# Scores of the next attention tile moved behind the turn of a tile's second unit

### Which function is being tuned?

```python
qh = q.reshape(B, Sq, HEADS, hd).transpose(0, 2, 1, 3)     # HEADS = 16, hd = 32
scores = jnp.einsum('bhqd,bhkd->bhqk', qh, kh) / math.sqrt(hd)
scores = jnp.where(causal[None, None], scores, -10000.0)
attn = jax.nn.softmax(scores, axis=-1)
out = jnp.einsum('bhqk,bhkd->bhqd', attn, vh)
# around it: x = x + tanh(g) * layer(layernorm(x))
```

### What was edited?

TensorE issues the scores of the next tile one step earlier: right behind the turn of a tile's second unit (i % 4 == 1) and ahead of the weighted sum of the unit before it, where it was ahead of the turn of the third unit (i % 4 == 2). The load of the kept state into the memory of `w2T` waits in addition for the first weighted sum of the last group.

```diff
@@ sync @@
             sp.wait_ge(s["out_done"], GROUPS * TT)
+
+            sp.wait_ge(s["o_done"], (GROUPS - 1) * UNITS + 1)
             sp.dma_start(kept_x[:, :, :], dram["kept"].rearrange("t p d -> p t d")).then_inc(s["v_in"], 16)
@@ tensor @@
             def step(g, i):
-                if i % 4 == 2 and i + 2 < UNITS:
+                unit_turned(g, i)
+                if i % 4 == 1 and i + 3 < UNITS:
                     scores(g, i // 4 + 1)
-                unit_turned(g, i)
                 if i >= 1:
                     unit_mixed(g, i - 1)
```

### Where does the old version spend its time?

How to read it: one execution, slowest core, us unless ns; L and a number is a source line. 1 busy time by engine, 2 the same in 40 slices (tenths; PEclk the granted TensorE clock), 3 DMA queues, 4 the chain that set the end, 5 groups by cost and what they waited for, 6 DMA issues and landing times. The chain is left out here.

```text
span 1135.2 us, 20252 instructions
## 1 busy us (share of the span) xinstructions
PE 981.2 (86%) x7310; PEld 444.2 (39%) x7340; DVE 857.7 (76%) x1326; ACT 630.9 (56%) x1069; POOL 522.6 (46%) x727
## 2 busy tenths in 40 slices
PE   6698969999998999988889998999888995697983
PEld 3244512222222222233344454445444453454541
DVE  8988879999998799966568845885788647854553
ACT  6699728889888788882224425432443153342440
POOL 4600524767666555015524534454578353442550
PEclk9899969999999899999999989999899987678996
DMA  5030042454445555308120004401079101013438
GB/s 190 10 103 1 29 148 87 131 163 136 138 152 164 142 188 155 104 29 165 52 49 20 21 27 117 98 11 38 33 112 143 49 33 61 1 67 105 131 108 296
DMA packets 91800, 108.02 MB, mean 95 GB/s; under 512 B 16675, under 2 KB 69046, under 8 KB 90678
## 3 DMA queue, kind: packets, MB, share of 16 engines
q1 hardware_dynamic: 72166, 74.70, 23.0%
q0 software_dynamic: 19536, 32.03, 10.7%
HBM read 75.57 MB, written 38.20 MB: 100 GB/s over the span
## 5 line engine op out<-in xcount | busy, mean ns | idle before, releaser
L754 DVE TENSOR_REDUCE maxima<-score_ps 128x2 f32<-128x1024 f32 x256 | 298.3, 1221 | 31.4 <-PE score_ps L792 30.9
L870 ACT ACTIVATE exp<-score_t_ps 128x512 f32<-128x512 f32 x512 | 278.4, 598 | 52.9 <-PE score_t_ps L810 42.6
L835 PE MATMUL mix_ps<-exp,weights_then_stacks 128*32 128x256 f32 x2048 | 174.5, 414 | 10.4 <-ACT mixed L884 10.4
L1272 POOL TENSOR_TENSOR masked<-masked,max 128x512 f32<-128x512 f32 x64 | 66.7, 1042 | 110.3 <-DVE max L1376 110.3
L792 PE MATMUL score_ps<-weights_then_stacks 48*128 48x512 f16 x512 | 103.4, 400 | 10.1 <-DVE maxima L754 6.6
L810 PE MATMUL score_t_ps<-weights_then_stacks 49*128 49x512 f16 x512 | 102.5, 396 | 7.0 <-DMA weights_then_stacks<-maxima_rows 3.6
L835 PEld LDWEIGHTS mix_ps<-exp,weights_then_stacks 128*32 128x32 f32 x2048 | 56.9, 149 | 108.6 <-issue 52.1
L1920 ACT ACTIVATE silu<-bank 128x512 f32<-128x512 f32 x44 | 26.2, 597 | 120.6 <-PE bank L1656 120.6
L400 PE MATMUL nf_acc<-w_step,w_diag 128*128 128x512 bf16 (+1 forms) x264 | 60.6, 383 | 16.5 <-POOL w_diag L271 9.8
L1681 PE MATMUL bank<-w3T,tile_rows 128*128 128x512 bf16 x248 | 69.8, 379 | 0.9 <-issue 0.7
L810 PEld LDWEIGHTS score_t_ps<-weights_then_stacks 49*128 49x128 f16 x512 | 25.5, 93 | 110.7 <-ACT exp L870 80.7
(11 more groups left out here) (243 smaller groups left out, 2013.2 us busy)
## 6 DMA issues: line engine op xcount, KB each, us to landing
weights_then_stacks<-pieces_dram SPq DMA_DIRECT2D x128, 96.0 KB, 2.3
mix_dram<-mixed SPq DMA_DIRECT2D x32, 256.0 KB, 2.4
pieces_dram<-tile_rows POOLq DMA_DIRECT2D x28, 256.0 KB, 2.8
experts<-in_e_w POOLq DMA_DIRECT2D x24, 256.0 KB, 5.5
w1T<-sorted_dram SPq DMA_DIRECT2D x39, 129.0 KB, 2.2
weights_then_stacks<-in_ctx_v SPq DMA_DIRECT2D x16, 256.0 KB, 3.8
experts<-mix_dram SPq DMA_DIRECT2D x4, 1024.0 KB
experts<-inv_sums_dram SPq DMA_DIRECT2D x4, 1024.0 KB
```

The lines of the kernel that those rows point to most:

```text
L754: dve.tensor_reduce(both, sps[s % 2][:, :, :], AX, ALU.max).then_inc(s_used, 1)
L835: ins = pe.matmul(mix_ps[32 * j:32 * j + 2 * R, cols], vt[b % 2][:, t, :, 4 * (g % 2) + j], ex[2 * t + j % 2][:, j // 2, cols], start=(r = ...
L870: act.activation(ex[s][:, a, :], stp[u % BANKS][:, :], ACT.Exp, scale=0.25).then_inc(st_used, 1)
L1272: pool.tensor_tensor(m[:, :, :], m[:, :, :], top[u % 2][:, :].unsqueeze(2).to_broadcast([P, 4, P]), ALU.subtract).then_inc(s["shifted"], 1)
```

### What were the times without the change?

| | |
|---|---|
| time, median of 3 runs (lowest to highest) | 1137.27 us (1136.41 to 1140.7) |
| profiled execution, its own time | 1136.99 us |
| its span | 1135.2 us |
| TensorE matmul busy | 981.2 us, 86% |
| VectorE busy | 857.7 us, 76% |
| ScalarE busy | 630.9 us, 56% |
| GpSimd busy | 522.6 us, 46% |
| TensorE busy from 640 to 700 us | 57.99 of 60 us |
| TensorE busy from 930 to 992 us | 39.16 of 62 us |
| VectorE busy from 930 to 992 us | 47.10 of 62 us |

### What was expected?

The prediction took TensorE to bound the first three groups, and VectorE with the chain from masking to the exponential the last. Its sum, 1137.3 + 2 - 0.6, was put near 1138.5 us, between 1133 and 1143.

### Faster or slower?

The kernel needs nearly the same time, 0.5% more.

The changed kernel takes 1144.17 us (median of 21 runs, 1141.37 to 1156.01), beside 1138.51 us for the kernel before (21 runs, 1135.56 to 1144.44). The ratio is 1.005, with a 95% interval of 1.0033 to 1.0067: slower by about 5.7 us. The profiled execution took 1141.37 us, the shortest of the 21, with a span of 1139.6 us, 4.4 us more than the span of before.

What follows compares the result with a forecast made beforehand.

Steps and rivals of the forecast that it cites:

- 1137.3 + 2 - 0.6: Whole kernel: 1137.3 us, plus 2 for tiles waiting in the first three groups, minus 0.6 gained in the last group.
- The four score banks must be read out first: TensorE's moved scores wait until masks free the banks; 0.2 to 0.8 us lost for a tile in the first three groups.
- The sum: Whole kernel: 1137.3 + 2 - 0.6, near 1138.5 us; chance 0.78 for within 0.5%.
- TensorE has nearly no idle time in the first three groups: There the scores interleave with the next group's feed-forward products, so a wait of TensorE costs time.
- The waits for masks: First three groups: TensorE waits for masks to free score banks, 0.2 to 0.8 us a tile, 1 to 3 over nine.
- The wait of the first group's second tile: Turn of unit 1 ends at 593.42, mask of unit 3 at 594.18: TensorE stands 0.76 us, getting 0.55 back.
- The last group was to gain 0.6 us: Last group: scores start 0.59 us earlier for two tiles; the tile at unit 5 loses about what one gains.
- VectorE as the limit: If VectorE alone set the end, up to 12 us of its waits for scores come off: 1125; faster by over 0.5%: 0.10.
- The way to slower that was named: Three full groups: later turn back delays division, state and next first product, 2 us each: 1144.5; chance of slower 0.12.
- The added wait of the kept-state load: The kept-state load's extra wait costs nothing, being far ahead of its use.

### Why was the prediction wrong?

The main cause of the slow-down is a load that comes too late. In the second of the four groups the keys of the third tile are loaded behind three 1024 KB loads in the same queue and land 25.4 us after their issue. In their old place the scores came 1.4 us after the landing. In the new one TensorE stands for 3.16 us in front of them, 2.7 of it after their bank is free, and then runs at the lower clock for some microseconds; that group's attention went from 67.1 to 73.2 us (in a second trace the wait was 1.59 us and the group took 70.7). With this one tile alone moved in the kernel before, the kernel took 1145.18 us against 1139.36. With it alone put back in the changed kernel it took 1140.9 against 1145.64. With its keys loaded ahead of the three large loads the changed kernel took 1140.24, against 1139.36 of the kernel before; the keys then land in 3.3 us.

- The forecast was 1138.5 us within 1133 to 1143, as no change of note (its terms, 1137.3 + 2 - 0.6, add up to 1138.7); measured were 1144.17 us, 0.5% more than before. The step that failed is "The four score banks must be read out first": it took the banks for all that the moved scores wait for. They also read the keys, and whether those are there 3.7 us sooner was not looked at. The sum therefore has no term for the one place that set the result.
- That TensorE has nearly no idle time in the first three groups was right only in part. In the kernel before it was busy for 61.7 of 67.8 us, 61.6 of 67.1 and 59.9 of 68.8; the stretch from 640 to 700 us that was read for it lies for the most part behind the first group, which ends at 650. At the place that matters it holds: from 728 to 735 us of the kernel before TensorE was busy for 7.00 of 7.00 us, and the wait for the keys was not hidden.
- The waits for masks were forecast at 0.2 to 0.8 us lost for a tile, 1 to 3 us over nine tiles, and that size was right. In the trace they are 5.3 us in six places, of which about half is had back. The first group's 67.4 us, where it had taken 67.8, hide this: before, 5 us of it ran at a clock of 0.70. At an equal clock the moved scores cost 1.3 us in the first group, 0.7 to 0.9 in the second (with the keys out of the way) and some 0.6 in the third. The wait of the first group's second tile, read as 0.76 us, was 1.31; the line that it was read from lies in that slow stretch. With the late keys taken out, by the earlier load or by the tile put back, the kernel stood at a ratio of 1.0017 (0.9992 to 1.0043) or 1.0025 (0.9997 to 1.0052), 1.9 to 2.8 us over before. That agrees with the sum, but neither interval excludes no change (with the earlier load and the second tiles' scores put back it was 1.0038, 1.0013 to 1.0063, which does), and the single traces do not carry a rest of this size. Where it lies stays open.
- The last group was to gain 0.6 us. From its first to its last scores it took 35.0 us, 35.1 before: nothing to speak of. (In the two changed kernels with the keys ahead it was 33.7 and 33.8; the cause of that stays open.)
- VectorE as the limit, with up to 12 us to gain, was rightly given little. Its wait for scores fell from 20.2 to 10.3 us, and its wait for the second feed-forward product rose from 13.7 to 27.6.
- The way to slower that was named, a later turn back that holds up the division and the next first product for 2 us in each of three groups, gave 1144.5 us and so nearly the measured time, but by luck: the cause is another. The hold-up itself is there. In the third group the mask that reads the moved scores comes 0.7 us later in the changed kernel although the scores are 3.2 us sooner. At an equal clock all that the moved scores cost is 0.6 to 1.3 us a group, and not 2.
- The added wait of the kept-state load cost nothing that shows: the load was issued at 954.59 us and landed 6.7 us later, and the first sum that reads it comes after 1120 us.

### What carries over to other kernels?

Before an instruction is moved ahead, list everything that it reads and writes, and for each the time at which it is there in the profile; the smallest margin is the most by which the move can bring it forward. A load that shows no wait may be only just in time: take its issue plus its time to landing and compare it with its first reader. Where a small load stands behind large ones in a queue and is wanted first, issue it first; here that cost nothing that shows (1138.1 us against 1139.36 with the scores in their old place), and it gave nothing until the reader was moved. And before two traces are compared by stage, compare the granted clock of the stage: a stretch at the lower level hid 1.3 us of added time in one group.

### What did the runs show of the hardware?

The same 256 KB of keys took 25.4 us to land behind three loads of 1024 KB, and 3.3 us ahead of them, from the same queue. The Trainium skill, in "DMA: Bandwidth & Descriptors", section "Queues, rings and completion order", says that each DMA engine takes the descriptors of a queue's ring in their order; the two times agree.

A wait of 3.16 us cost TensorE more than itself: the granted clock was 0.99 before it and 0.70 and 0.68 in the two stretches from its start (6 and 5 us), and the scores behind it took 2.09 us instead of 1.17. Waits for the same keys of 3.72 and 1.59 us in two other executions were followed by scores of 2.09 and 2.07 us; with the keys loaded first, and so without the wait, the clock was 1.00 in the same two stretches. The Trainium skill, in "TensorE: Matmul & The Clock Gate", section "What's actually happening", says that the throttled state is the default and that activity releases it, which agrees. A wait of about this length doesn't always do so: in the third group a wait of 2.54 us in front of a first feed-forward product was followed by a clock of 0.72 over 6 us in two executions (the changed kernel, and with one tile put back), and in the kernel before a wait of 2.65 us at the same place was followed by 1.00.
